# Feed-forward of a large-kernel convolution and RWKV-style block: inputs turned on VectorE, outputs of one chunk beside the hidden layer of the next

## What was changed

Loads. Each image's mix and tokens now come as blocks of 32 pixels (partitions) by 32 channels, in four slots: slots 0 to 2 hold 32 of the 56-pixel pair's 112 positions for all 28 pairs, slot 3 the last 16 positions, once for even and once for odd pairs. A block column has its channels in four quadrants of 32 partitions, each loaded by a DMA of its own: 60 DMAs per image instead of 2. There is one buffer of each tensor for an image instead of two, and a slot is loaded again when its last chunk has been turned. So a chunk is no longer 4 whole pairs but 14 pairs by 32 positions (slot 3: 28 by 16).

Turning. VectorE transposes 32 x 32 blocks from SBUF to SBUF, three instructions of 128 x 448 per chunk: the mix's low channels, the tokens' low channels, and the end channels of both together. TensorE's 16 transposes and the four PSUM banks that held their results are gone. ScalarE reads the rounded part of the mix from SBUF; the rest of the low channels is subtracted by GpSimd instead of VectorE.

PSUM: three banks for hidden tiles, one for the receptance, and two sets of two for the outputs.

Order. The lists are now `body(i, s)`: TensorE does the receptance of chunk s+1 and then, for each of six tiles, the five output matmuls of chunk s ahead of the five hidden matmuls of chunk s+1; the receptance's end comes after the third hidden tile. VectorE finishes chunk s ahead of the last clip of chunk s+1 and turns the mix of chunk s+2 between the first clips. The result of the gate's product stays in PSUM, and the stores go out twice per image, half an image each.

```diff
-        X = [m.sb(f"ffn_mix{u}", [PXC, C, PJ]) for u in range(2)]
-        T = [m.sb(f"ffn_tok{u}", [PXC, C, PJ]) for u in range(2)]
+        XL = m.sb("ffn_mix_low", [128, 4 * SLOT])
+        TL = m.sb("ffn_tok_low", [128, 4 * SLOT])
+        EL = m.sb("ffn_mix_tok_ends", [128, 4 * SLOT])
+        XT = [m.sb(f"ffn_mixT_low{u}", [128, TC]) for u in range(2)]
+        TT = [m.sb(f"ffn_tokT_low{u}", [128, TC]) for u in range(2)]
+        ET = m.sb("ffn_mixT_tokT_ends", [128, NCH, TC])
...
-        z_ps = [m.ps(f"f_mixT_ps{i}") for i in range(2)]
-        t_ps = [m.ps(f"f_tokT_ps{i}") for i in range(2)]
-        h_ps = [m.ps(f"f_hid_ps{i}") for i in range(2)]
-        v_ps = [m.ps(f"f_out_ps{i}") for i in range(2)]
+        HB = 3
+        r_ps = m.ps("f_r_ps")
+        h_ps = [m.ps(f"f_hid_ps{i}") for i in range(HB)]
+        v_ps = [[m.ps(f"f_out_ps{i}_{c}") for c in range(2)] for i in range(2)]
...
+        def steps(eng, body):
+            body(0, -1)
+            with eng.Fori(0, PAIRS - 1) as i:
+                for s in range(CH):
+                    body(i, s)
+            for s in range(CH):
+                body(PAIRS - 1, s)
...
+            def receptance_end(i, n):
+                pe.wait_ge(res_done, at(i, 2, 2 * n + 2))
...
+            def hidden(i, n, h):
+                pe.wait_ge(relu_done, at(i, HT, HT * n + h - HB + 1 + HT))
...
+            def outputs(i, n, h):
+                first, end = v_ps[n % 2][0][:, 0:TC], v_ps[n % 2][1][:, 0:TC]
+                k_hi, k_lo = kk[n % 2]
+                if h == 0:
+                    pe.wait_ge(g_ready, at(i, 2, 2 * n + 2 + 2))
+                    pe.wait_ge(res_done, at(i, 2, 2 * n + 1))
+                pe.wait_ge(kl_ready, at(i, HT, HT * n + h + 1 + KW))
...
+            def body(i, s):
+                more = exists(i, s + 1)
+                if more:
+                    receptance(i, s + 1)
+                for h in range(HT):
+                    if s >= 0:
+                        outputs(i, s, h)
+                    if more:
+                        hidden(i, s + 1, h)
+                    if more and h == 2:
+                        receptance_end(i, s + 1)
...
+            def gate_end(i, n):
+                act.wait_ge(gv_done, at(i, 2, 2 * n + 2))
+                act.wait_ge(r_summed, at(i, 1, n + 2))
+                act.activation(sg[n % 2][1][:, :], v_ps[n % 2][1][0:C1, 0:TC], ACT.Sigmoid).then_inc(g_ready, 1)
...
+            def body(i, s):
+                if exists(i, s + 1):
+                    gate_low(i, s + 1)
                     for h in range(HT):
-                        act.wait_ge(relu_done, i * (CH * HT) + (HT * n + h + 1 + HT))
-                        act.activation(whole[h % KW][:, :], whole[h % KW][:, :], ACT.Square).then_inc(kk_ready, 1)
-                        act.wait_ge(kk_ready, i * (CH * HT) + (HT * n + h + 1))
-                        act.activation(rounded(kk[n % 2][0][:, h, :]), whole[h % KW][:, :], ACT.Copy
-                                       ).then_inc(kh_ready, 1)
-                    if n + 1 < CH or not last:
-                        high_of_mix(i, n + 1)
-                    act.wait_ge(v_ready, i * (CH * 2) + (2 * n + 1 + 4))
-                    act.wait_ge(v_summed, i * CH + (n + 1))
-                    act.activation(v_rest[:, :], v_ps[1][C1:2 * C1, 0:TC], ACT.Copy).then_inc(v_rest_ready, 1)
-
-            high_of_mix(0, 0)
-            with act.Fori(0, B // 2 - 1) as i:
-                images(i, False)
-            images(B // 2 - 1, True)
+                        if s >= 0 and h == HT - 1:
+                            rest_of_out(i, s)
+                        square(i, s + 1, h)
+                        if h in (1, 2):
+                            high_of_mix(i, s + 2, h == 2)
+                        if h == 3:
+                            rest_of_r(i, s + 1)
+                        if h == 4:
+                            gate_end(i, s + 1)
...
+                    if h == 1:
+                        rest_of_mix(i, s + 2)
...
+                dve.transpose(XT[n % 2][:, :], free(XL[:, :], pattern, offset)).then_inc(xt_done, 1)
...
+                dve.transpose(ET[:, n % NCH, :], free(EL[:, :], pattern, offset)).then_inc(et_done, 1)
...
+                dve.transpose(TT[n % 2][:, :], free(TL[:, :], pattern, offset)).then_inc(tt_done, 1)
...
+                for c in range(2):
+                    rows = rows_of[c]
+                    if c == 0:
+                        dve.wait_ge(v_ready, at(i, 2, 2 * n + 2 + 4))
+                        dve.wait_ge(g_ready, at(i, 2, 2 * n + 2 + 2))
+                    else:
+                        dve.wait_ge(v_rest_ready, at(i, 1, n + 1))
+                        dve.tensor_add(banks[1], banks[1], v_rest[:, :]).then_inc(v_summed, 1)
+                        dve.wait_ge(v_summed, at(i, 1, n + 1 + 1))
+                    dve.tensor_mul(gated[c], banks[c], sg[n % 2][c][:, :]).then_inc(gv_done, 1)
+                    if n % NCH in (0, 3) and c == 0:
+                        dve.wait_ge(stored[n % NCH // 3], image_of(i, n) * 32 + 32)
+                    dve.wait_ge(gv_done, at(i, 2, 2 * n + c + 1 + 4))
+                    if c == 0:
+                        dve.wait_ge(tt_done, at(i, 1, n + 1))
+                        dve.wait_ge(et_done, at(i, 1, n + 1))
+                    dve.tensor_tensor(free(res[c][rows, :], *to), free(gated[c], *back),
+                                      free(turned_tok[c], ahead), ALU.add).then_inc(res_done, 1)
...
+                    clip(i, s + 1, 0)
+                    turn_mix(i, s + 2)
+                    clip(i, s + 1, 1)
+                    turn_ends(i, s + 2)
+                    clip(i, s + 1, 2)
+                    rest_of_end(i, s + 2)
+                    clip(i, s + 1, 3)
+                    turn_tok(i, s)
+                    clip(i, s + 1, 4)
+                    sum_r(i, s + 1)
+                    if s >= 0:
+                        finish(i, s)
+                    clip(i, s + 1, 5)
...
+            def quadrant(t, q, slot, src, first, image, signal):
+                base = first * PXC * row + p0 * row
+                to = t[q * BLK:(q + 1) * BLK, slot * SLOT:(slot + 1) * SLOT].rearrange("p (g r) -> p g r", g=QG)
+                pieces = [(0, BLK, 0)] if slot < 3 else [(0, 16, 0), (16, 32, 1)]
+                for lo, hi, skip in pieces:
+                    run = G * PJ - skip
+                    sp.dma_start(to[lo:hi, :, 0:run],
+                                 dram(src, sp.snap(image * (G * PJ) + (base + skip)) if not isinstance(image, int)
+                                      else image * (G * PJ) + base + skip,
+                                      [[row, hi - lo], [PXC * row, QG], [1, run]])).then_inc(signal, 16)
...
+            def load_mix(image, slot):
+                for q in range(4):
+                    quadrant(XL, q, slot, mix_d, q * QG, image, xe_loaded[slot])
+                for q in range(2):
+                    quadrant(EL, q, slot, mix_d, (4 + q) * QG, image, xe_loaded[slot])
+                for q in range(2):
+                    quadrant(EL, 2 + q, slot, tok_d, (4 + q) * QG, image, xe_loaded[slot])
+            def load_tok(image, slot):
+                for q in range(4):
+                    quadrant(TL, q, slot, tok_d, q * QG, image, t_loaded[slot])
...
+                for n, done, load in ((s + 2, et_done, load_mix), (s, tt_done, load_tok)):
+                    if n < 0 or n % NCH not in LAST or not exists(i, n + NCH):
+                        continue
+                    if load is load_mix:
+                        sp.wait_ge(xt_done, at(i, 1, n + 1))
+                    sp.wait_ge(done, at(i, 1, n + 1))
+                    load(image_of(i, n) + 1, LAST[n % NCH])
+                if s >= 0 and s % NCH in (3, 6):
+                    store(i, s)
...
+                    sp.dma_start(dram(out, where[0], [[HW, (C0, C1)[c]], [1, HALF]]),
+                                 res[c][rows_of[c], half * HALF:(half + 1) * HALF]).then_inc(stored[half], 16)
```

More of the change, by code:

```diff
@@ L1458, in feed_forward, with at, image_of, exists @@
         res_done = m.sem("result_ready")
-        stored = [m.sem(f"result_stored{u}") for u in range(2)]
+        stored = [m.sem(f"result_stored{n}") for n in range(2)]
         block = ctx.enter_context(nc.Block())
         CH = 2 * NCH
+        PAIRS = B // 2
         W_LOADS = 128
[L1464 to L1469, removed]
+        def at(i, per, count):
+            return i * (CH * per) + count
+        def image_of(i, n):
+            return i * 2 + n // NCH
+        def steps(eng, body):
[5 more added lines that the diff above has]
+                body(PAIRS - 1, s)
+        def exists(i, n):
+            return not isinstance(i, int) or CH * i + n < CH * PAIRS
+        def pixels(n):
+            slot, half = ORDER[n % NCH]
+            return ([[2, PJ // 2], [PJ, BLK]], slot * SLOT) if slot == 3 else (
```

(26 more changed lines are left out.)

293 lines of the change are left out of this document (150 added, 143 removed).

## The program it belongs to

```python
xf = _ln(tok, ln2_g, ln2_b)
xi = _omni(xf.transpose(0, 2, 1).reshape(B, C, H, W), ffn_alpha, ffn_w1, ffn_w3, ffn_w5)
xf2 = xi.reshape(B, C, T).transpose(0, 2, 1)
kk = jnp.square(jax.nn.relu(xf2 @ ffn_wk.T))         # 192 -> 768
kv = kk @ ffn_wv.T                                   # 768 -> 192
ffn_out = jax.nn.sigmoid(xf2 @ ffn_wr.T) * kv        # the receptance gate
tok = tok + gamma2 * ffn_out
```

## Baseline

| | us |
|---|---|
| median of 3 runs | 5738.92 |
| lowest, highest | 5737.85, 5740.73 |
| the profiled execution | 5746.31 |
| its span on the core | 5744.5 |
| TensorE busy | 4958.8 (86%) |
| VectorE, ScalarE, GpSimd busy | 3658.5, 3643.2, 3557.9 |

### Profiler output for the unedited kernel

How to read it: one execution, slowest core, us unless ns; L and a number is a source line. 1 busy time by engine, 2 the same in 40 slices (tenths; PEclk the granted TensorE clock), 3 DMA queues, 4 the chain that set the end, 5 groups by cost and what they waited for, 6 DMA issues and landing times. The chain is left out here.

```text
span 5744.5 us, 78454 instructions
## 1 busy us (share of the span) xinstructions
PE 4958.8 (86%) x23504; PEld 3919.4 (68%) x23504; DVE 3658.5 (64%) x5126; ACT 3643.2 (63%) x7348; POOL 3557.9 (62%) x2995
## 2 busy tenths in 40 slices
PE   7979999979867776776767855997999999999999
PEld 7969999867724343443443434776888888888888
DVE  4423333377679999999999885774555555555555
ACT  0037777656667887877877874665555555555555
POOL 0037777667679888888888873774444444444444
PEclk9989999989988898888988877998999999999999
DMA  8977777599830321321323117996223223223220
GB/s 217 265 195 194 188 194 188 144 237 264 224 73 23 79 68 41 95 57 46 76 49 80 46 45 180 254 262 156 56 72 75 56 57 90 56 57 79 67 58 23
DMA packets 389352, 672.78 MB, mean 117 GB/s; under 512 B 21356, under 2 KB 347580, under 8 KB 369788
## 3 DMA queue, kind: packets, MB, share of 16 engines
q1 hardware_dynamic: 335296, 512.94, 38.4%
q10 hardware_dynamic: 53744, 156.21, 7.4%
HBM read 435.23 MB, written 233.87 MB: 116 GB/s over the span
## 5 line engine op out<-in xcount | busy, mean ns | idle before, releaser
L1617 POOL TENSOR_TENSOR hidden_part<-hidden_whole,hidden_part 128x448 fp32r<-128x448 f32 x672 | 753.0, 1158 | 1026.5 <-ACT hidden_part L1582 1026.0
L713 POOL TENSOR_TENSOR omni_in_part<-omni_norm,omni_in_part 113x448 fp32r<-113x448 f32 x384 | 607.3, 1592 | 207.4 <-ACT omni_in_part L772 203.6
L1486 PE MATMUL f_out_ps<-hidden_part,ffn_wv_parts 128*128 128x448 f32 (+1 forms) x3360 | 722.1, 370 | 0.7 <-POOL hidden_part L1617 0.7
L1486 PEld LDWEIGHTS f_out_ps<-hidden_part,ffn_wv_parts 128*128 128x128 f32 (+1 forms) x3360 | 578.5, 177 | 104.6 <-POOL hidden_part L1617 35.3
L1660 DVE TENSOR_SCALAR hidden_whole<-f_hid_ps 128x448 f32<-128x448 f32 x672 | 417.5, 622 | 251.8 <-POOL hidden_part L1617 150.8
L87 PE MATMUL omni_ps<-omni_in_part,omni_band_part 113*112 113x448 f32 x1152 | 440.0, 382 | 113.6 <-POOL omni_in_part L713 78.6
L1087 PE MATMUL proj_ps<-mixT_low,kvr_weights_low 128*128 128x448 f32 x672 | 355.6, 614 | 203.5 <-ACT k_all L1151 160.0
L1272 POOL TENSOR_TENSOR input_times_v<-input_factor,v_all 128x448 f32<-128x448 f32 x336 | 420.8, 1252 | 157.8 <-ACT input_factor L1156 143.4
L1089 PE MATMUL proj_ps<-mixT_ends,kvr_weights_ends 128*128 128x448 f32 x1008 | 513.3, 593 | 0.0
L87 PE MATMUL dw_ps<-dw_in_part,dw_band_part 112*112 112x432 f32 (+3 forms) x1344 | 474.5, 353 | 41.8 <-POOL dw_in_part L514 41.8
L88 PE MATMUL dw_ps<-dw_in_part,dw_band_part 112*112 112x432 f32 (+3 forms) x1344 | 474.9, 353 | 0.0
(11 more groups left out here) (182 smaller groups left out, 13287.7 us busy)
## 6 DMA issues: line engine op xcount, KB each, us to landing
xin<-x SPq DMA_DIRECT2D x16, 2352.0 KB, 13.1
x_pointwise<-xp ACTq DMA_DIRECT2D x16, 2352.0 KB, 18.7
dw_in<-x_pointwise SPq DMA_DIRECT2D x24, 1568.0 KB, 24.3
y_gelu<-dw_out ACTq DMA_DIRECT2D x24, 1568.0 KB, 13.2
omni_in<-y_gelu SPq DMA_DIRECT2D x24, 1568.0 KB, 23.0
att_mix<-omni_out ACTq DMA_DIRECT2D x24, 1568.0 KB, 12.7
residual_pairs<-y_gelu SPq DMA_DIRECT2D x16, 2352.0 KB, 11.9
tok<-residual_pairs SPq DMA_DIRECT2D x16, 2352.0 KB, 9.0
```

Source lines behind the costliest of these rows:

```text
L713: pool.tensor_tensor(rounded(inner(p[1])), z[u][:, :, cc, :], inner(p[0]), ALU.subtract).then_inc(in_split, 1)
L1486: return pe.matmul(bank, rounded(w), rounded(x), start=start, stop=stop)
L1617: pool.tensor_tensor(rounded(kk[n % 2][1][:, h, :]), whole[h % KW][:, :], kk[n % 2][0][:, h, :], ALU.subtract).then_inc(kl_ready, 1)
```

## On the chip

Change in run time: -2.5%.

| | us |
|---|---|
| changed kernel, median of 4 runs | 5597.36 (5593.28 to 5600.66) |
| kernel before, beside it, 4 runs | 5739.82 (5737.85 to 5741.22) |
| ratio | 0.9752 [0.9735 to 0.9769] |

The change makes the kernel 142.5 us faster, 2.5%. The forecast was 5562: the time lies in its range, but 35 us of the forecast's 177 us did not come. Nearly all of them are inside the last stage. The profiled span falls from 5744.5 to 5596.2 us, and 3950 us of it are stages that the change does not touch.

The account below looks back on a forecast made before the run. TensorE's instruction count was taken to bound the feed-forward. Start 3962.0 + products 1574.2 + stalls 21.3 + end 10.1 = 5567.6 us, taken as 5562 after the profiled-to-median difference; range 5535 to 5640.

Parts of the forecast that it names:

- a chain that alternates between VectorE and ScalarE: Sign in the changed profile's chain of waits that would show the forecast wrong and rival 1 right.
- 188.2 us off TensorE's path: Feed-forward: 16 transposes per chunk removed, 0.83 + 0.85 us x 112; 68 products remain, 14.06 us per chunk.
- the ring: Dependency loop per chunk through ScalarE and VectorE, clips, squares, copies, gates and finish: 13.7 us, 0.35 under TensorE's 14.06.
- VectorE's transposes at 0.62 us: Three 128x448 transposes per chunk on VectorE, each priced like an ordinary pass; bounds 0.622 and 2.015 us.
- rival 2: Slow VectorE transposes: from about 1.1 us, chunk = 13.7 + 3(x - 1.1); at 2.02 us, 5835 us; chance 0.05.
- The second gate done 0.55 us into the next chunk: TensorE's tightest wait: outputs 0 needs the gate at 1.03 us, leaving 0.5 us to spare.
- rival 1: The ring of VectorE and ScalarE sets the chunk, 14.4 to 15.0 us; 5634 us in all; chance 0.22.
- GpSimd's and SP's parts cost nothing: GpSimd's subtractions, 8.1 us per chunk, stay hidden; SP's 60 loads per image take 34 of 98.4 us.
- Rival 3: Small loads go one at a time: 132 us per image instead of 98.4, 6100 us in all; chance 0.03.
- Start +1.0, end +5.7, drain 1.1: Last stage: TensorE starts 1 us later, 10.1 us follow its last product against 4.4, last body waits 1.1.
- Filling 2.7 us: First body: TensorE finishes the hidden layer after some 8 us, but the second gate comes at 11.6.
- Loop edges, 7 x 2.5 = 17.5 us: Seven loop edges inside the ring, 2.4 + 1.3 us late less 0.5-1.0 to spare; bounds 0.4 and 3.7 each.

Follow-up runs that it names:

- flat_act: Changed kernel with only ScalarE's feed-forward list written out, the other engines keeping the loop; 5563.97 us.
- flat: Changed kernel with all five feed-forward instruction lists written out, no loop; 5556.65 us.
- tok_early_flat: Changed kernel with all lists written out and VectorE turning the tokens right behind clip 2, not between clips 3 and 4; 5555.35 us.
- hidden_ahead: Changed kernel with TensorE's hidden matmuls of chunk s+1 ahead of the output matmuls of chunk s at each tile; 5583.46 us.
- copy: Changed kernel with VectorE's three transposes per chunk replaced by plain copies of the same elements, output differing from the reference; 5600.99 us.
- clip3_ahead_flat: Changed kernel with all lists written out and VectorE's clip 3 ahead of the rest of the mix's end half; 5597.25 us.

## Looking back

### Why the prediction was right, and where not

The time lies in the range, and what was taken off TensorE did pay. But two of the forecast's terms were wrong in opposite directions, and one of its own signs against it, a chain that alternates between VectorE and ScalarE, is what the profile shows.

- *188.2 us off TensorE's path; 68 products per chunk remain, 14.06 us.* The first half is right: TensorE's f_mixT and f_tokT groups are gone. The chunk takes 14.11, near 14.06, but that is partly luck. Where TensorE does not wait, its 68 products take 13.87 to 13.91 us in most chunks, and the 14.11 is set by the ring that was put at 13.7. (112 x 14.06 is 1574.7, not 1574.2.)
- *VectorE's transposes at 0.62 us.* Wrong, 1.07 us, between the bounds taken. The time did not suffer because of the threshold that rival 2 named: up to about 1.1 us they fit into VectorE's idle time, and beyond it the formula comes close (16.8 by it, 16.85 measured). The Trainium skill (Vector Engine (DVE) Microarchitecture Reference, The reshape front-end and per-opcode configuration) has one element per cycle per lane; the trace does not bear it out for these strided reads of 4-byte elements, 1.07 us against 0.62 for the same element count. A copy with the same strided reads took 0.62 when GpSimd was idle, which speaks against the stride as the cause; but no run turned elements that lie side by side, so it is not shown.
- *The second gate done 0.55 us into the next chunk, 0.5 to spare.* There is no margin: one chunk starts at 4626.90, the gate is done at 4627.85, 0.95 in, and outputs 0 needs it at 1.03; in three chunks of four it comes about 0.2 us too late. Each edge adds to that.
- *The ring, 13.7 us.* 14.12 in the chain: rival 1's mechanism, at a smaller price than the 14.4 to 15.0 it was given. Of the 0.4 us missed some 0.2 are the rest of the mix's end, 0.85 us beside GpSimd's pass where 0.6 was taken.
- *GpSimd's and SP's parts cost nothing.* Nearly right: VectorE waits for no load, four loads are issued in 1.75 to 1.87 us, 0.46 each, and land in 2.0 to 2.6 us (medians) without holding anything up, and TensorE waits for GpSimd only at the start and the last tile. Rival 3 is out. GpSimd's part in the ring, just named, was put at nothing.
- *Start +1.0, end +5.7, drain 1.1.* -0.9, +4.6 and 0.86 (0.54 for the gate, 0.32 for the last split). At the start the weights came 2.4 us later, counted from the end of the stage in front, and not 4.6. The last store took 4.9 us of the 5.5 taken.
- *Filling 2.7 us.* The gate wait is 2.89, the size forecast. But the first chunk takes 10.30 us for 38 products (7.86), partly a slow pace that before had too, and the second 19.84, of which 2.9 are slow products behind the wait: 8 in all.
- *Loop edges, 7 x 2.5 = 17.5 us.* This is the term that was mis-sized: 6 x 6.8 = 41. That the edge falls inside the ring was right; what it is made of was not. The prediction's 3.7 us are 2.4 of VectorE's gap and 1.3 of ScalarE's table load. The trace of after has no table load at an edge, and VectorE's gap (2.15 us, in front of the clip at 4173.97) runs beside ScalarE's and ends before it. What sets the edge is ScalarE's own gap, 3.72 to 4.38 us, and then 0.38 to 0.66 more (`flat_act`: 33 of the 41 us). That 3.72 is near 3.7 is chance. The gap could be read in the trace of before, in front of a table load where ScalarE waited for nothing else:

```profile
4406.94 1.28 ACT L1571 ACT_TABLE_LOAD   x1 [3.56 <-issue]
```

The delay meets TensorE twice, at the mix's end and at the second gate: 1.06 + 2.72 = 3.8 us of standing for the 2.5 taken (3.7 less 0.5 to 1.0 is 2.7 to 3.2, not 2.5). And behind each of the six pauses of 2.7 us TensorE came back at the lower clock and paid 2.6 us again, which the forecast left out. There are six jumps back, not seven: the copy behind the loop is entered without one.

Loop edges and filling are off by 24 + 5 = 29, the usual chunk by 5 and scattered stalls by 4, the start and the end by -3: 35 us, the difference between 5562 and 5597.

Open: why TensorE's products come 0.204 us apart in some chunks and 0.208 in others (a chunk takes 13.88 or 14.37 by it, or 14.1, and neighbours make up for each other). No run made the ring itself shorter, so how much of the 0.2 us between 14.11 and 13.88 it would give is not shown. The fastest are `flat` and `tok_early_flat`, 5556.65 and 5555.35, not to be told apart; `hidden_ahead` with the lists written out was not tried.

### What to carry to other kernels

When work leaves the full engine, walk the loop's edge as carefully as the steady turn: the ring that was slack before is now at the bound, and any fixed gap in it (here an engine's jump back) reaches the full engine. Price a stall of TensorE with what can follow it, since the clock may fall too. When two bounds are within 1% of each other, a chunk of the forecast length does not tell which one holds: look for short waits in the timeline. And before bringing an instruction forward, ask which engine the next step really waits for.

### What the runs showed of the hardware

- VectorE's transpose of 128x448 fp32 in blocks of 32x32, read in strides, takes 1.07 us, with or without a GpSimd pass beside it; a clip of the same size from PSUM takes 0.61.
- A plain copy of 128x448 fp32 with strided reads took 0.62 us with no GpSimd pass under way (`copy`). Begun during such a pass, it ended 0.48 us after the pass did, up to 1.3 us in all. So did the subtraction of 64x448 with both operands in SBUF: 0.85 us on the mean in the changed kernel, 1.27 in `clip3_ahead_flat`. The two cases are read from the traces; no run took GpSimd's work away.
- ScalarE needs about 4 us for a jump back in this list (gaps of 3.72 to 4.38 us), with nothing to wait for.
- After each of its six pauses of 2.7 us at the edges, the changed kernel's products come 0.37 us apart for some 5.6 us, then 0.207 again; after the pauses of 1.06 to 1.50 us just before five of them, they did not slow down. Length alone does not decide it: in `hidden_ahead` no slow products followed a pause of 2.70 us, and 3.0 us of them followed one of 1.97.
